# Quantising in two goes, filling a scratch area in quarters inside the first loop, folding biases behind the expert blocks

### What does this kernel compute?

```python
def _bitlinear(x, w_latent):             # w_fc is 512 x 128, w_proj is 128 x 512
    scale = jax.lax.stop_gradient(jnp.clip(jnp.mean(jnp.abs(w_latent), axis=1, keepdims=True), 1e-05, None))
    tern = jnp.clip(jnp.round(w_latent / scale), -1.0, 1.0)
    w = w_latent + jax.lax.stop_gradient(tern - w_latent)
    return x @ (w * scale).T
h = _bitlinear(x, w_fc) + gate * (x @ v.T @ fast_b.T @ u.T)
r = jnp.maximum(h, 0.0)
return _bitlinear(r * r, w_proj)
```

### Which lines change?

The four w_fc tiles are loaded with one DMA and quantised together as 128x512 in one go, w_proj in a second; both loads are issued first and have buffers of their own. The two steps that used a scalar of each partition become a tensor operation with a broadcast. The fill of y2_d leaves the preamble: each iteration of the first loop fills a quarter of it by SyncE's queue from cmask, and only the middle block waits for it. In the middle block folding the biases moves from ahead of the expert blocks to behind them, on SyncE, TensorE and VectorE.

```diff
+                sp.dma_start(tiles(lat[0]), inp["L1_ffn_w_fc"].rearrange("(m p) n -> p m n", p=P)).then_inc(quant_in, 16)
+                sp.dma_start(lat[1], inp["L1_ffn_w_proj"]).then_inc(proj_in, 16)
...
-                for m in range(NM + 1):
-                    if m > 0:
-                        sp.wait_ge(q_ready, m)
-                    if m < NM:
-                        sp.dma_start(lat[:, 0:P], inp["L1_ffn_w_fc"][m * P:(m + 1) * P, :]).then_inc(quant_in, 16)
-                    else:
-                        sp.dma_start(lat, inp["L1_ffn_w_proj"]).then_inc(quant_in, 16)
                 sp.wait_ge(xn_in, 16)
...
                 act.dma_start(rows_d.rearrange("(p k) n -> p k n", p=P),
                               xrow[:, None, 0:ROW].to_broadcast([P, (NE + 1) * REGION // P, ROW])).then_inc(filled, 16)
-                act.dma_start(y2_d.rearrange("(p k) n -> p k n", p=P),
-                              xrow[:, None, 0:P].to_broadcast([P, (NE + 1) * REGION // P, P])).then_inc(y2_filled, 16)
...
-                for m in range(NM + 1):
-                    cols = P if m < NM else HID
-                    dve.wait_ge(quant_in, 16 * (m + 1))
-                    if m > 0:
-                        dve.wait_ge(q_pe, m)
-                    w, a, q = lat[:, 0:cols], absw[:, 0:cols], qw[:, 0:cols]
+                for m, parts in enumerate((NM, 1)):
+                    dve.wait_ge((quant_in, proj_in)[m], 16)
...
+                    w, a, q = lat[m], absw, qw[m]
+                    total, mean, per_mean = rows[:, 0:parts], rows[:, 4:4 + parts], rows[:, 8:8 + parts]
                     then(nc.vector.tensor_scalar(a, w, -1.0, None, ALU.mult))
                     then(nc.vector.tensor_tensor(a, a, w, ALU.max))
-                    then(nc.vector.tensor_reduce(rows[:, 0:1], a, AX.X, ALU.add))
...
-                    then(nc.vector.tensor_scalar(q, w, rows[:, 2:3], 2.0, ALU.mult, ALU.min))
-                    then(nc.vector.tensor_scalar(q, q, -2.0, ROUND, ALU.max, ALU.add))
+                    then(nc.vector.tensor_reduce(total, by_row(a), AX.X, ALU.add))
...
+                    then(nc.vector.tensor_tensor(by_row(q), by_row(w), over(per_mean), ALU.mult))
+                    then(nc.vector.tensor_scalar(q, q, 2.0, -2.0, ALU.min, ALU.max))
+                    then(nc.vector.tensor_scalar(q, q, ROUND, None, ALU.add))
...
             dve.wait_ge(scattered, 16 * PLACES)
-            dve.wait_ge(y2_filled, 16)
...
         def experts2_dve(dve, s):
             then = in_turn(dve, s["chain"])
-            fold_bias_dve(dve)
             table_dve(dve, then, BLOCKS_2)
...
+            fold_bias_dve(dve)
             dve.wait_ge(scattered, 16 * PLACES)
...
         def experts2_pool(pool, s):
-            pool.wait_ge(y2_filled, 16)
+            pool.wait_ge(y2_filled, 16 * BATCH)
...
                     sp.dma_start(tiles(xn[:]), xin).then_inc(x_in, 16)
+
+                    y2_part = y2_d.rearrange("(b r) n -> b r n", b=BATCH)[bass.ds(b, 1)].rearrange("o (p k) n -> p (o k) n", p=P)
+                    sp.dma_start(y2_part, cmask[:, None, 0:P].to_broadcast([P, (NE + 1) * REGION // BATCH // P, P]))\
+                        .then_inc(y2_filled, 16)
...
-                fold_bias_sp(sp)
                 blocks_sp(sp, ex, BLOCKS_2, inp["L2_ffn_W"], 3 * HID, None, ex["xt"], PLACES)
+                fold_bias_sp(sp)
...
-                fold_bias_pe(pe)
                 blocks_pe(pe, ex, BLOCKS_2, 1, 2, 2 * HID, False)
+                pe.wait_ge(ex["y_free"], BLOCKS_2)
+                fold_bias_pe(pe)
```

More of the change, by code:

```diff
@@ L234, in transformer @@
         top[0] = 0
-        lat = take(HID)
+        lat = [take(HID) for _ in range(2)]
         absw = take(HID)
-        qw = take(HID)
+        qw = [take(HID) for _ in range(2)]
         rows = take(16)
@@ L254, in tiles, with of_tile @@
             return a.rearrange("p (a n) -> p a n", n=n)
+        def of_tile(a, i):
+            return a[:, i * P:(i + 1) * P]
         early, rect, late = score_chunks()
@@ L269, in transformer @@
         quant_in = sem("quant_in")
+        proj_in = sem("proj_in")
         weights_in = sem("weights_in")
@@ L390, in then, with by_row, over @@
                     dve.wait_ge(q_dve, n[0])
-                for m in range(NM + 1):
-                    cols = P if m < NM else HID
-                    dve.wait_ge(quant_in, 16 * (m + 1))
-                    if m > 0:
-                        dve.wait_ge(q_pe, m)
-                    w, a, q = lat[:, 0:cols], absw[:, 0:cols], qw[:, 0:cols]
+                for m, parts in enumerate((NM, 1)):
+                    dve.wait_ge((quant_in, proj_in)[m], 16)
+                    def by_row(a):
+                        return a.rearrange("p (m n) -> p m n", m=parts)
+                    def over(a):
+                        return a[:, :, None].to_broadcast([P, parts, HID // parts])
+                    w, a, q = lat[m], absw, qw[m]
+                    total, mean, per_mean = rows[:, 0:parts], rows[:, 4:4 + parts], rows[:, 8:8 + parts]
                     then(nc.vector.tensor_scalar(a, w, -1.0, None, ALU.mult))
                     then(nc.vector.tensor_tensor(a, a, w, ALU.max))
-                    then(nc.vector.tensor_reduce(rows[:, 0:1], a, AX.X, ALU.add))
-                    then(nc.vector.tensor_scalar(rows[:, 1:2], rows[:, 0:1], 1.0 / cols, 1e-5, ALU.mult, ALU.max))
-                    then(nc.vector.reciprocal(rows[:, 2:3], rows[:, 1:2]))
-                    then(nc.vector.tensor_scalar(q, w, rows[:, 2:3], 2.0, ALU.mult, ALU.min))
-                    then(nc.vector.tensor_scalar(q, q, -2.0, ROUND, ALU.max, ALU.add))
+                    then(nc.vector.tensor_reduce(total, by_row(a), AX.X, ALU.add))
+                    then(nc.vector.tensor_scalar(mean, total, parts / HID, 1e-5, ALU.mult, ALU.max))
+                    then(nc.vector.reciprocal(per_mean, mean))
+                    then(nc.vector.tensor_tensor(by_row(q), by_row(w), over(per_mean), ALU.mult))
+                    then(nc.vector.tensor_scalar(q, q, 2.0, -2.0, ALU.min, ALU.max))
+                    then(nc.vector.tensor_scalar(q, q, ROUND, None, ALU.add))
                     then(nc.vector.tensor_scalar(q, q, -ROUND, 1.0, ALU.add, ALU.min))
@@ L410, in _ @@
                     then(nc.vector.tensor_tensor(a, a, w, ALU.add))
-                    nc.vector.tensor_scalar(q, a, rows[:, 1:2], None, ALU.mult).then_inc(q_ready, 1)
+                    nc.vector.tensor_tensor(by_row(q), by_row(a), over(mean), ALU.mult).then_inc(q_ready, 1)
+                    dve.wait_ge(q_ready, m + 1)
                 dve.wait_ge(sort_in, 2)
@@ L419, in _ @@
                 then(nc.vector.tensor_scalar(absw, psS[1], gate, None, ALU.mult))
-                dve.wait_ge(q_pe, NM + 1)
+                dve.wait_ge(q_pe, 2)
                 nc.vector.tensor_tensor(wfc[:], absw, psS[0], ALU.add).then_inc(q_out, 1)
@@ L429, in _ @@
                 pe.wait_ge(consts, 14 + NE)
-                for m in range(NM + 1):
+                for m, bank in enumerate((psS[0], psO)):
                     pe.wait_ge(q_ready, m + 1)
[L432 to L436, removed]
+                    for k in range(NM):
+                        last = nc.tensor.transpose(of_tile(bank, k), of_tile(qw[m], k), ident[:])
                     last.then_inc(q_pe, 1)
@@ L503, in add_x @@
             nc.tensor.matmul(bank, xT[:, i * P:(i + 1) * P], ident[:], start=True, stop=False)
-        def of_tile(a, i):
-            return a[:, i * P:(i + 1) * P]
         def stats_dve(dve, j, k, i, src):
@@ L1915, in _ @@
                 sp.dma_start(xb[:], x2_d[0]).then_inc(next_in, 16)
+                blocks_sp(sp, ex, BLOCKS_2, inp["L2_ffn_W"], 3 * HID, None, ex["xt"], PLACES)
                 fold_bias_sp(sp)
-                blocks_sp(sp, ex, BLOCKS_2, inp["L2_ffn_W"], 3 * HID, None, ex["xt"], PLACES)
                 sp.wait_ge(bias_in, 48)
@@ L1922, in _ @@
             def _(pe):
+                blocks_pe(pe, ex, BLOCKS_2, 1, 2, 2 * HID, False)
+                pe.wait_ge(ex["y_free"], BLOCKS_2)
                 fold_bias_pe(pe)
-                blocks_pe(pe, ex, BLOCKS_2, 1, 2, 2 * HID, False)
             @block.scalar
```

### What did one profiled run look like?

How to read it: one execution, slowest core, us unless ns; L and a number is a source line. 1 busy time by engine, 2 the same in 40 slices (tenths; PEclk the granted TensorE clock), 3 DMA queues, 4 the chain that set the end, 5 groups by cost and what they waited for, 6 DMA issues and landing times. The chain is left out here.

```text
span 3217.7 us, 52070 instructions
## 1 busy us (share of the span) xinstructions
PE 2606.6 (81%) x19172; PEld 2068.6 (64%) x19172; DVE 2244.1 (70%) x4214; ACT 1852.5 (58%) x4363; POOL 1556.9 (48%) x1473
## 2 busy tenths in 40 slices
PE   1998799889987998777688876888768887688867
PEld 0465556555655565577577766777667776677757
DVE  2167516751675168523999969999699996999964
ACT  0364536453645355422877748777487774877743
POOL 0141314131413142312987729877298772987725
PEclk8999999989998999888999998999989999899988
DMA  9400000000000000075000000000000000000005
GB/s 239 130 2 1 5 10 2 1 5 10 2 1 5 10 2 1 18 274 185 4 8 1 1 4 4 7 1 1 4 4 7 1 1 4 4 7 1 1 28 161
DMA packets 75363, 93.12 MB, mean 29 GB/s; under 512 B 9325, under 2 KB 61340, under 8 KB 74985
## 3 DMA queue, kind: packets, MB, share of 16 engines
q1 hardware_dynamic: 24388, 51.54, 4.9%
q10 hardware_dynamic: 45540, 27.93, 3.6%
q0 software_dynamic: 5184, 10.29, 1.0%
HBM read 61.58 MB, written 28.62 MB: 28 GB/s over the span
## 5 line engine op out<-in xcount | busy, mean ns | idle before, releaser
L1701 POOL TENSOR_TENSOR arena<-arena 128x1536 f32<-128x1536 f32 (+9 forms) x480 | 1035.7, 2185 | 293.1 <-DVE arena L1765 247.7
L1569 PE MATMUL psum<-ident,arena 128*128 128x128 f32 (+7 forms) x7168 | 880.6, 282 | 293.3 <-ACT arena L1670 286.2
L1569 PEld LDWEIGHTS psum<-ident,arena 128*128 128x128 f32 (+7 forms) x7168 | 806.9, 139 | 397.5 <-ACT arena L1670 351.1
L1660 ACT ACTIVATE arena<-arena 128x64 f32<-128x64 f32 (+7 forms) x2048 | 708.2, 485 | 122.0 <-PE psum L1578 122.0
L1765 DVE TENSOR_TENSOR arena<-arena,psum 128x1536 f32<-128x1536 f32 (+9 forms) x480 | 494.7, 1064 | 52.8 <-ACT arena L1670 45.1
L1670 ACT ACTIVATE arena<-arena 128x1536 f32<-128x1536 f32 (+2 forms) x288 | 406.7, 1416 | 177.5 <-DVE arena L1751 177.5
L901 POOL TENSOR_SCALAR arena<-arena 128x512 f32<-128x512 f32 (+3 forms) x512 | 263.9, 532 | 498.5 <-DVE arena L864 498.3
L1751 DVE TENSOR_TENSOR arena<-arena,psum 128x1536 f32<-128x1536 f32 (+9 forms) x480 | 493.8, 1063 | 14.3 <-POOL arena L1701 12.5
L822 ACT ACTIVATE arena<-arena 128x512 f32<-128x512 f32 (+3 forms) x512 | 281.8, 552 | 183.2 <-DVE arena L857 183.2
L518 POOL TENSOR_SCALAR veps<-mv 128x1 f32<-128x1 f32 x112 | 21.5, 192 | 615.2 <-DVE mv L513 610.5
L775 PEld LDWEIGHTS psum<-ident,arena 128*128 128x128 f32 x1280 | 142.4, 145 | 169.9 <-ACT arena L833 84.7
(11 more groups left out here) (274 smaller groups left out, 3619.2 us busy)
## 6 DMA issues: line engine op xcount, KB each, us to landing
arena<-in_L_ffn_W SPq DMA_DIRECT2D x39, 768.0 KB
arena<-in_L_ffn_W SPq DMA_DIRECT2D x23, 514.0 KB
rows_d<-xrow ACTq DMA_DIRECT2D x1, 9504.0 KB, 51.0
y_d<-xrow ACTq DMA_DIRECT2D x1, 9216.0 KB
arena<-rows_d SPq DMA_DIRECT2D x62, 66.0 KB
y_d<-arena POOLq DMA_DIRECT2D x39, 64.0 KB
arena<-in_L_ffn_h_w ACTq DMA_DIRECT2D x2, 1024.0 KB
wa<-in_L_attn_W_attn ACTq DMA_DIRECT2D x1, 1536.0 KB
```

The source lines that it names most:

```text
L1569: last = nc.tensor.matmul(ps[ch.half][0:rows, to:to + P], buf[:, c:c + rows], ident[:], start=first, stop=False, is_transpose=True, skip_g ...
L1660: nc.scalar.activation(by_key[:, 0:HD - r, j], keys[:, h, 0:HD - r], ACT.Exp, bias=NB[:, j:j + 1], scale=Q3[tt % 2][:, j:j + 1]).then_inc( ...
L1701: last = nc.gpsimd.tensor_tensor(of_piece(D3[n % 5], piece), q, keys_on(K3[tt % 2], k, nk, w), ALU.mult)
```

### How fast was the old version?

| what | value |
|---|---|
| median of 3 runs | 3225.54 us |
| the profiled execution, its own time | 3221.55 us |
| its span in the trace | 3217.7 us |
| its granted TensorE clock, mean | 0.946 of full |
| TensorE, VectorE, ScalarE, GpSimd busy | 81%, 70%, 58%, 48% |
| w_proj's quantisation on VectorE, twelve operations | 45.06 to 51.21 us |
| first loop, first and second iteration begin (TensorE) | 78.84 and 397.31 us |
| after its first norm GpSimd begins to scatter | 103.20 us |
| GpSimd's next work after the scatters, second norm | 145.40 us |
| DMA in 50 to 70 us, in 90 to 110 us | 205 and 309 GB/s |

### Did it help?

Faster: a run takes 1.6% less time than it did.

The changed kernel takes 3174.4 us (median of 4 runs, 3172.94 to 3177.92) against 3227.34 us for the kernel before in the same comparison (4 runs, 3220.49 to 3230.01). The ratio is 0.9842, 95% interval 0.9827 to 0.9857: about 51 us less, between 46 and 56. The profiled executions took 3174.18 and 3221.55 us, with spans of 3169.8 and 3217.7 us, so the two traces have 47.9 us between them to account for; the profiled execution of the kernel before was 5.8 us under its median, that of the changed kernel at its median.

What follows compares the result with a forecast made beforehand. The prediction took the kernel to be bound by waits, not an engine, where the change acts. From 3225.5 us it took 39.5 (preamble) and 9.5 (middle block): 3176 us, between 3167 and 3188; faster 0.97, same 0.02, slower 0.01.

Steps and rivals of the forecast that it cites:

- the 40 us: Preamble: without y2_d's fill holding ScalarE's queue, the first loop opens near 39.5 us instead of 78.86, saving 39 to 40 us.
- slack for the quantisation: Preamble: quantising in two goes of some 6.5 us each, from about 9 us on, ends before 30 us.
- The terms of the preamble: Block end: weights landed by 33.17 us, perhaps 1 to 2 later; 3.57 us matmuls, VectorE's last addition, 0.95 to loop start.
- Fills under compute: First loop: rows_d's fill lands near 84 us, up to 93; GpSimd's wait from 64 stays hidden; quarters run under compute.
- The middle block: Between the loops: the table comes 11.3 us earlier with the fold no longer ahead of it; 9.5 us saved.
- The term of the scatters: Middle block: the scatters, which the row loads await, keep about 1 to 2 us of the table's 11.3 us.
- The fold behind the blocks: Middle block's end: the fold takes 6 to 9 us beside the last store and the gathers, so it costs nothing.
- The step that failed: First loop: the sum had no term for a change in its length; the quarters were to run under compute.
- The sum: Whole kernel: 3225.5 less 39.5 (preamble) less 9.5 (middle block), about 3176 us.
- strongest way to the other side: Quarters hold up each iteration 11.5 us, 46 in all, and the fold is exposed, 11.3: about 3234 us; slower 0.01.

### Why the prediction came out right, and where it did not

**The main cause of the measured time is the preamble's end: the first loop opens at 38.67 us instead of 78.86, which is 40.2 of the 47.9 us between the two traces.** The prediction said 39.5. Before, ScalarE's queue was held for 44.74 us by issuing a second 9 MB fill (of y2_d) behind a first (of rows_d), and the block could not end. With that fill whole and still ahead of the loop, but issued on SyncE's queue instead, its issue took 0.68 us and the loop opened at 37.58 us; it was then the next load on SyncE's queue, one of 256 KB, that was held, for 36.43 us. So the hold was the place in the queue, not the transfer. Of the 40.2 us, 18.8 come from the fill's move and 21.4 from the new quantisation behind it; the moved fold gives another 9.9 us, and the first loop took 4.7 us back.

**The gain needs two parts of the change together.** The forecast gave the 40 us to the fill, with slack for the quantisation in its new form, which was right (done at 20.00 us). It did not say what the old form would have held: two holds stood one behind the other. With the fill alone moved the loop opened at 60.07 us and the kernel took 3208.28 us, 17 us less than the kernel before by the ratio of their runs; with the quantisation alone changed it took 3231.1 us against 3228.16, no difference. The second term, 21.4 us, appears only once the first is gone.

**The terms of the preamble.** The forecast let the weights land 1 to 2 us later; ScalarE's first fill, which waits for them, was issued at 34.21 against 32.51 us, 1.7. It counted from 33.17 us, where the second fill was issued, 0.66 too late, and took 0.95 us from the block's end to the loop, where 0.55 us passed after VectorE's last addition; so the loop opened 0.8 us earlier than forecast. It had quantising begin at about 9 us, in two goes of 6.5 us. It began at 4.42, since w_fc, issued first, landed in 3.5 us, and the goes took 7.5 and 8.1 us; off the path, so that changed nothing.

**Fills under compute.** The forecast was that rows_d's fill would land between 84 and 93 us, with GpSimd waiting for it from about 64, and that GpSimd would still be in time, "barely", and that the quarters would run under compute. GpSimd waited from 60.2 us, the fill landed near 88.4, and 3.83 us of idle time were left before the second norm, which wanted GpSimd at 102.57, not at 106. With y2_d's whole fill beside it, on SyncE's queue, rows_d's took 72.0 us and VectorE waited 10.65 us: the margin is real and small.

**The middle block.** The forecast was 9.5 us: 11.3 us from the table, less 1 to 2 us that the scatters would keep. The first expert block came 11.2 us earlier relative to the block's opening, and the whole block up to the second loop became 9.9 us shorter (149.7 against 159.5). The term of the scatters was mis-sized, and another was missing. SyncE waits 5.0 us for the scatters, so that the row loads are issued only 6.4 us earlier instead of 11.3, but the rows then no longer queue behind five weight loads and land 2.6 us after their issue instead of 7.5. Then 1.4 us go again within the 39 blocks; one gap of 1.3 us on TensorE shows no releaser in the trace, and its cause was not looked for. The fold behind the blocks ended at 1460.08 us, under the gathers, as forecast. With the fold alone moved the kernel took 9 us less (5 to 14).

**The step that failed: the first loop was taken to last as long as before.** The forecast had no term for its length. In the traces it took 1279.7 instead of 1275.0 us, 4.7 us given back. The first iteration's opening, up to the load of the next sequence, was 2.6 us shorter (22.08 against 24.72, with TensorE busy for 17.23 against 20.33), as its matmuls ran at the higher clock. Each of the four stretches from one load to the next or to the loop's end was 1.2 to 2.4 us longer. It is not the quarters: without them, and with the whole fill in the preamble, iterations took 320.80 and 320.84 us; with them, and the fill alone moved, 318.49 and 319.65. TensorE was busy for 284.4 us in the first and 281.2 in the fastest of the second, with the same 1883 matmuls, and VectorE and ScalarE for the same time. The low level of the granted clock covered more of the iteration. Added up over slices of 1 us, each of the changed kernel's first three iterations had three low stretches, of about 10, 3.4 and 17 us; in the kernel before the first and the third had only those of 10 and 17 us, and the second ones of 3.4, 3.4 and 17. Why a stretch falls there in one kernel and not in another was not shown. Nor was it shown that it belongs to the kernel: each has one trace, and other executions of the changed kernel had mean clocks from 0.950 to 0.954, of the kernel before from 0.945 to 0.955.

**The sum.** Forecast 49 us (39.5 and 9.5), measured about 51 (46 to 56) by the ratio and 47.9 in the traces. The traces split as 40.2 for the preamble, less 4.7 in the first loop, 9.9 in the middle block, and 2.5 in the rest, where nothing was changed. Of this last term 0.8 us lie at the second loop's opening and 1.9 in the last block; the loop between them is as long in both traces within 0.3 us. From SyncE's first weight load to the end, the last block took between 86.5 and 92.8 us in the traces of six kernels that all had it unchanged, so its 1.9 us cannot be put down to the change. That the total came so near, 3174.4 against 3176 us, is in part luck: the 4.7 us lost and the 2.5 us gained were both outside the forecast and offset each other by half.

The forecast's strongest way to the other side was that the quarters are exposed, 11.5 us each, with the fold exposed too. A quarter does take 12.3 us to land, but with the fill alone moved the loop, all four quarters in it, took 1275.2 us against 1275.0 in the kernel before.

### What carries over to other kernels?

Read what a block's end waits for on every engine, and the issue time of its last DMA too: a long bar on a DMA queue holds the engine behind it as surely as a wait. When one such hold is taken away, price the next in line before giving the whole gain to the first; parts tested one by one can show nothing and be worth half of the gain together. Work that only has to be done by the end of a block, like the fold here, goes beside the latency that ends the block, not ahead of the table that starts its loads.

### What did the runs show of the hardware that was not expected?

- Issuing a DMA behind a large one on the same queue held the queue for most of the large one's transfer: 44.74 and 46.72 us behind rows_d's fill (9504 KB) on ScalarE's, 36.43 us for a 256 KB load behind y2_d's on SyncE's. In all three the hold ended 5.6 to 6.4 us before the large one had landed. On a queue of its own the 9216 KB fill took 0.68 us to issue. The Trainium skill ("DMA: Bandwidth & Descriptors", section "Issuing engines are not separate DMA queues") states that starting DMAs from several engines saves only the sequencer's time to initiate them, "which is usually small relative to the DMA itself". Here the measurement differs: that time was 44.74 us, nearly the 51.0 us of the transfer ahead.
- The same section states that DMAs of different issuing engines run on the same 16 engines and interleave. The trace agrees: issued 0.06 us apart on two queues, the two fills landed after 72.0 and 73.1 us, where rows_d's took 51.0 us with the other fill queued behind it.
- Iterations of the same code took 318.2 to 319.9 us in four kernels, and 320.8 to 321.2 in two (leaving out one iteration with a wait for a fill), whether a quarter of the fill was in them or not. TensorE was busy for 279.8 to 282.5 us in the four and 284.2 to 284.4 in the two, VectorE and ScalarE for the same time within 0.2 us. In the changed kernel the granted clock is 0.50 of full (1.2 of 2.4 GHz) in stretches of each iteration, as in this row of its windows, with TensorE busy for 8.37 of 10.00 us:

```profile
574.20:584.20 10.00, 8.37 (x38) 5.73 (x40) 9.55 (x28) 5.99 (x15) 4.10 (x6) 0.50 0.01 2
```

- Two openings of the first loop with a recorded clock of 1.00 differ by a factor of 1.8: eight 128x512 matmuls took 3.70 us in the changed kernel and 6.77 us with y2_d's fill on the other queue, and the same piece of work 22.08 against 26.09 us. The two fills are not the reason: both were still running when the next eight such matmuls took 3.70 us there as well. In the kernel before, two such matmuls took 2.07 us at a recorded 0.50, and two took 2.08 us here at a recorded 1.00. So in this early stretch the durations point to the low level, and the record does not show it.
